# Score chunks of four slots instead of five, and lookups four slots earlier

## What was changed

Stage a is moved in the list of slots. A chunk of scores had five slots on VectorE, of which the last held no work of the chunk; it now has four, and TensorE's matmuls of the chunks move with them. Pair sums move from slot 33 to 29, pair indices from 34 to 30, the four pairs of heads from slots 36 to 55 to slots 32 to 51, and what follows them (indices and weights, ScalarE's exponential, the transposition of the addresses) by four slots as well. No instruction is added or taken away.

```diff
-FINAL, FINAL_SLOTS = 36, 5
+FINAL, FINAL_SLOTS = 32, 5
...
-ROW_SLOT = 58
+ROW_SLOT = 54
 ROW_BYTES = 4 * ROW
-SIM_SLOTS = (9, 16, 21, 26)
+SIM_SLOTS = (9, 15, 19, 23)
 CARRIED_SLOT = 2
 DIAG_SLOT = 3
-TOP_SLOT, TOP_STEP = 13, 5
+TOP_SLOT, TOP_STEP = 13, 4
...
-                if slot == 33:
+                if slot == FINAL - 3:
                     chain.ready()
                     pairs(m.cs[:, :, :], m.top[:, 0:HEADS, :], m.top[:, HEADS:16, :])
-                if slot == 34:
+                if slot == FINAL - 2:
```

## The computation

```python
def _pk(x, Wq_pk, pk_keys):
    b, n, _ = x.shape
    q = (x @ Wq_pk).reshape(b, n, P, HEADS, DIM_KEY).transpose(2, 0, 1, 3, 4)
    sim = jnp.einsum('pbnhd,pkhd->pbnhk', q, pk_keys)
    scores, idx = jax.lax.top_k(sim, PK_TOPK)
    idx0 = idx[0]
    idx1 = idx[1] * NUM_KEYS
    index = (idx0[..., :, None] + idx1[..., None, :]).reshape(b, n, HEADS, PK_TOPK * PK_TOPK)
    score = (scores[0][..., :, None] + scores[1][..., None, :]).reshape(b, n, HEADS, PK_TOPK * PK_TOPK)
    final_scores, pk_idx = jax.lax.top_k(score, FINAL_TOPK)
    final_indices = jnp.take_along_axis(index, pk_idx, axis=-1)
    final_scores = jax.nn.softmax(final_scores, axis=-1)
    return (final_scores, final_indices)
...
k = jnp.einsum('bnhk,bnhkd->bnhd', kv_scores, keys_table[ind])
v = jnp.einsum('bnhk,bnhkd->bnhd', kv_scores, values_table[ind])
```

## The kernel as it stood

| | |
|---|---|
| time of the profiled execution | 10244.74 us |
| span | 10243.0 us |
| PE / PEld busy | 7641.5 (75%) / 6038.6 (59%) |
| DVE busy | 7120.0 (70%) |
| ACT busy | 2651.3 (26%) |
| POOL busy | 7533.8 (74%) |
| indirect DMAs on POOL | 7144 (`idx_g`) + 704 (`idx_l`) |
| accumulator reads after the lookups, L1142 | 7680, 79 ns each |

### One profiled run, no edit

One profiled execution on the slowest core, in us unless ns is written; L12 is line 12 of the kernel. 1 busy time (PEld: TensorE's weight loads), 2 busy tenths in 40 slices (PEclk: granted clock), 3 DMA queues, 4 the chain that ended last, 5 costly groups with the idle time before them and its releaser, 6 DMA issues. The chain is left out here.

```text
span 10243.0 us, 225542 instructions
## 1 busy us (share of the span) xinstructions
PE 7641.5 (75%) x39808; PEld 6038.6 (59%) x39808; DVE 7120.0 (70%) x37711; ACT 2651.3 (26%) x7819; POOL 7533.8 (74%) x7891
## 2 busy tenths in 40 slices
PE   4777777777777777777777777777777777777777
PEld 3565656656555655566556566665655665565655
DVE  5667777677677676676776776767767767767663
ACT  0222222222222222222222222222222222222223
POOL 5777777777777777777777777777777777777773
PEclk8888888888888888888888888888888888888887
DMA  3433333333333333333333333333333333333331
GB/s 104 111 111 110 110 110 110 110 110 110 111 110 110 110 110 110 110 109 110 110 110 110 111 110 111 110 110 110 110 110 110 110 111 111 110 110 111 110 109 48
DMA packets 498558, 1110.89 MB, mean 108 GB/s; under 512 B 171200, under 2 KB 244928, under 8 KB 496896
## 3 DMA queue, kind: packets, MB, share of 16 engines
q0 software_dynamic: 377856, 1032.30, 35.6%
q1 hardware_dynamic: 82368, 47.44, 1.8%
q10 hardware_dynamic: 36864, 18.95, 0.8%
HBM read 1093.81 MB, written 4.19 MB: 107 GB/s over the span
## 5 line engine op out<-in xcount | busy, mean ns | idle before, releaser
L427 POOL DMA_INDIRECT ring<-table,idx_g x7144 | 6835.6, 957 | 2277.4 <-issue 2128.8
L499 PE MATMUL G<-ring,diag 128*128 128x256 f32 x15744 | 4276.2, 423 | 677.8 <-ACT kv_g L770 581.3
L499 PEld LDWEIGHTS G<-ring,diag 128*128 128x128 f32 x15744 | 3227.8, 213 | 1411.7 <-issue 817.2
L1186 DVE TENSOR_TENSOR diag<-E,w_g 128x512 f32<-128x512 f32 x2048 | 1393.8, 683 | 903.0 <-PE G L499 867.1
L1142 DVE SCALAR_TENSOR_TENSOR junk<-iota,posf,ci 128x54 f32<-128x54 f32 x7680 | 1583.9, 270 | 6.9
L427 POOL DMA_INDIRECT ring<-table,idx_l x704 | 669.9, 952 | 214.7 <-issue 189.1
L841 ACT ACTIVATE catt<-catt,cnm 128x128 f32<-128x128 f32 x1024 | 395.8, 388 | 1036.3 <-DVE cnm L1256 871.8
L1142 DVE DVE_READ_ACCUMULATOR junk<-iota,posf,ci 128x1 f32 x7680 | 608.7, 79 | 0.0
L714 PE MATMUL G<-rows,diag 128*128 128x256 f32 x640 | 278.7, 617 | 289.1 <-PEq L1432 289.1
L487 PE MATMUL A<-wsim,hand_a 128*128 128x512 f32 x512 | 305.8, 682 | 229.1 <-DVEq L1107 171.7
L460 PE MATMUL A<-ident,ah 128*128 128x128 f32 x128 | 51.5, 403 | 520.7 <-DVE ah L1028 520.7
(11 more groups left out here) (257 smaller groups left out, 11519.3 us busy)
## 6 DMA issues: line engine op xcount, KB each, us to landing
rows<-table SPq DMA_DIRECT2D x22528, 1.0 KB
rows<-table ACTq DMA_DIRECT2D x18432, 1.0 KB
ring<-table,idx_g POOLq DMA_INDIRECT x7144
ring<-table,idx_l POOLq DMA_INDIRECT x704
params_sb<-params SPq DMA_DIRECT2D x1, 6010.0 KB, 17.5
ax<-x SPq DMA_DIRECT2D x64, 64.0 KB, 2.3
aadj<-adj SPq DMA_DIRECT2D x64, 64.0 KB, 2.2
cadj<-adj SPq DMA_DIRECT2D x64, 64.0 KB
```

Source lines behind the costliest of these rows:

```text
L427: pool.indirect_dma_start(out=m.ring[:, n % RING, k, :], out_offset=None, in_=dram["table"], in_offset=bass.IndirectOffsetOnAxis(ap=column ...
L499: last = pe.matmul(m.G0[:, 0:ROW], m.diag[:, groups_before(h, r) % DIAGS, k, :], m.ring[:, n % RING, k, :], start=(opens and k == 0), stop ...
L1186: dve.tensor_tensor(m.diag[:, n % DIAGS, :, :], over(m.eye, 128, GROUP, 128, 1), over(m.w_g[:, at:at + GROUP], 128, GROUP, 128, 2), ALU.mult)\
```

## Expected

GpSimd's gathers and issue gaps, about 9,830 of 10243.0 us, were taken to pace the kernel and stay unaltered. With ring and turn-end waits out of reach, the sum was 0 give or take a few us: 10,239 us, within 10,225 to 10,254.

## Timing with the edit

Run time went up by 4.4%.

The changed kernel took 10692.52 us (median of 4 runs, 10681.77 to 10694.88) against 10240.19 us before: 452.3 us slower, ratio 1.0439 with a 95% interval of [1.0424, 1.0453]. Its profiled execution took 10681.77 us.

The account below looks back on a forecast made before the run.

Parts of the forecast that it names:

- The step that VectorE does not set the turn's end: At turn boundaries, booked at 108.0 us: VectorE idles 4.72 us before copying the next indices, so finishing earlier gains nothing.
- The step that VectorE runs the same work, only in other slots: On VectorE: same searches and same 7680 lookups of 270 ns, no instruction count altered; sum 0, give or take a few us.
- The premise that GpSimd's gathers pace the kernel: On GpSimd: 7144 + 704 indirect DMAs at 957 ns each plus 2324.9 us of issue gaps, together about 9,830 us.
- The 21 us of slack: In the turn shown, a group was summed by 5217.15; the gather replacing it began at 5238.08, leaving room for delay.
- a stalled ring: Slower case at GpSimd's ring buffers: less slack elsewhere, 2 us stall in each of 61 turns, about 10,360 us; chance 0.08.
- Lookups that crowd VectorE: Near slots 29 to 45: 30 lookups, 8.1 us or 10.5 with accumulator reads, delay diagonals and TensorE's release of ring buffers.

## Looking back

### Why the prediction was wrong

The prediction said no change, 10,239 us within 10,225 to 10,254; the changed kernel took 10692.52 us.

**The main cause.** The change moved not only VectorE's chunks but three of TensorE's chunk matmuls to earlier slots (16, 21, 26 to 15, 19, 23). The second and third chunk's wait there for VectorE to free the one bank of scores (129 waits over the span, against 65 before; the fourth chunk's didn't wait in either trace), and TensorE, which works its program in order, holds back the group sum, slice sums and transposes behind them. With the matmuls one slot later (16, 20, 24) and everything else as changed, the kernel took 10322.15 us against 10252.37 before: of 452.3 us lost, 382.5 came back. With the lookups put back alone and the matmuls left early, it took 10629.82 us against 10244.16, so 385.7 us stayed. One matmul moved from slot 16 to 15 in the kernel before, nothing else touched, cost 129.3 us.

**The step that VectorE does not set the turn's end, because it had been idle for 4.72 us there.** This step failed, and with it the sum. The idle time before VectorE's first copy of a turn is what the engines' meeting takes after its last work: 4.72 us in the turn read before, and 4.67 us after in a turn in which GpSimd itself stood idle for 8.53 us. Over 60 turns of each profile it was 5.0 us on the mean before and 4.7 after, at most 4.9. The row that told the truth had been on the table: GpSimd waited 1.9 us for that copy at the end of each of 50 turns, so the chain of TensorE and VectorE already ended most turns a little behind the gathers. Such a chain has no slack, and what lengthened it lengthened the turn: the turn went from 156.5 to 163.8 us, and GpSimd's wait for the copy from 108.0 to 542.3 us.

**The step that VectorE runs the same work, only in other slots, so that the sum is 0.** The instruction counts were right, 7680 lookups of 271 ns after the change. What was left out is that a slot is a place in an in-order program, on TensorE too; the matmuls' move was not priced at all. TensorE's matmul had stood two slots after VectorE's release of the bank; now it stood one slot after it. TensorE's wait for the bank went from 171.7 to 475.7 us over the span.

**The premise that GpSimd's gathers pace the kernel.** Half right. GpSimd's issue stayed the same (2324.9 and 2350.2 us of gaps), but it is a floor on the turn beside a second chain nearly as long, and the second one decided.

**The 21 us of slack before late sums would stall GpSimd's ring of gathered rows.** Right for the turn read, and beside the point: GpSimd's wait for ring buffers was 43.4 us before and 35.5 after. The route to a slower kernel that the prediction named, a stalled ring, was not the one.

**Lookups that crowd VectorE.** The delay does exist, but is small and goes elsewhere. With the chunk matmuls one slot later, lookups from slot 32 instead of 36 cost 46.9 us (10322.15 us over its 10252.37, less 10267.06 over its 10244.16). VectorE's second attention scores then start 101.2 us into the turn instead of 98.7, and TensorE's wait for ScalarE's exponentials of them goes from 197.2 us before the change to 384.3 over the span. The chunks' own density costs the other 22.9 us. My first theory after the result, that VectorE's order was free as long as TensorE's was kept, did not hold either: the kernel before with pair sums and pair indices in slot 31 and the lookups from slot 32 on took 10431.28 us against 10252.37.

**What stays open.** How the 382.5 us split between waiting and TensorE's lower clock after the wait (next section but one) wasn't tried apart. TensorE's busy time gives a hint: 7641.5 us before, 7720.3 after the change, 7638.2 with the matmuls one slot later, so some 80 us more work time stand beside 304.0 us more waiting for the bank.

### What to carry to other kernels

In a static order of slots, moving a producer moves its wait: look at what stands behind it on its own engine, and put independent work ahead of an instruction that waits for a buffer to be freed. An engine's idle time before a barrier's exit is slack only if it exceeds what the barrier itself takes; read instead who waits for whom on the far side, and treat a small regular wait there as a sign that the other chain is already the longer one. When two chains are nearly equally long, an order that suits one engine can cost the other chain more, as here.

### What the runs showed of the hardware

TensorE's clock fell while it waited for the bank. Windows of one turn before and then of one turn after, around the matmuls of the second chunk and, in the last line, the third (us, busy time of PE, PEld, DVE, ACT, POOL, granted clock PEclk, DMA share, GB/s):

```profile
5137.00:5139.40 2.40, 0.27 (x2) 0.03 (x1) 2.25 (x12) 2.40 (x14) 1.89 (x2) 1.00 0.42 114
5139.40:5141.50 2.10, 2.09 (x18) 1.28 (x18) 2.10 (x12) 0.51 (x4) 1.67 (x2) 1.00 0.40 107
```

```profile
5020.00:5025.00 5.00, 0.00 (x0) 0.00 (x0) 4.77 (x15) 3.19 (x16) 3.77 (x5) 0.79 0.42 110
5025.00:5030.00 5.00, 4.94 (x10) 3.17 (x10) 2.65 (x14) 2.44 (x8) 3.78 (x5) 0.53 0.38 110
5030.00:5033.00 3.00, 3.00 (x25) 2.59 (x25) 1.60 (x6) 0.00 (x0) 2.39 (x3) 1.00 0.44 119
...
5036.50:5040.00 3.50, 3.50 (x11) 1.92 (x11) 2.55 (x13) 0.60 (x1) 2.58 (x4) 0.51 0.34 105
```

In the turn before, TensorE idled 2.14 us ahead of the matmuls and still ran at 1.00, which is 2.4 GHz. In the turn after it idled 5.13 us and then ran at 0.53, close to the lower level of 1.2 GHz: the same pair of chunk matmuls took 2.04 us instead of 1.10, and the group sum behind it 3.28 instead of 1.99. After the third chunk's wait of 2.87 us it ran at 0.51. So a wait can be paid partly twice.

One turn doesn't show how often. Over 60 turns of each profile, the second chunk's pair of matmuls took 1.9 us or more in 28 turns before the change and in all 60 after it, the third chunk's in none before, where it didn't wait, and in 29 after. So the kernel before paid this in part already. In these traces the length of the wait alone doesn't decide: in the kernel before, after 2.72 us of idling each time, the second chunk's matmuls ran at 0.50 in the turn where they start at 3258.36 us and at 1.00 in the turn where they start at 3415.52.

The Trainium skill's page "TensorE: Matmul & The Clock Gate", section "What's actually happening", says that an idle TensorE drops to half its rate of 2.4 GHz; the trace agrees for the waits of 5.13 and 2.87 us, with 0.53 and 0.51, while after the 2.14 us it shows 1.00.
